# One core of a fused attention network: the order of key, value and query work inside a head group, and how GpSimd spreads its scaling and rope over the units

## The diff under test

The pieces get a new order: both query tiles are made a group ahead (targets g + 2 from the units 5 and 6), then the context pieces, and last "self" and "rem". The key transposes are spread over the units 2 to 5, where they stood in 4 and 5. GpSimd has one scaling step or two ropes in a unit, except unit 4 with a scaling step and a rope. The half-swapped product of the rope is one instruction over a view with its halves reversed, where it was two. Every scaling step has its own four columns of `rs`. Before the loop two pieces of the next group are made instead of one, and GpSimd scales and ropes the first query tile of the next group there.

```diff
-PIECES = ["q0", "q1", "self", "rem"] + [("ctx", i) for i in range((CT - 1) // 2)]
+PIECES = ["q0", "q1"] + [("ctx", i) for i in range((CT - 1) // 2)] + ["self", "rem"]
...
-JOBS_AT = [[("out", 0), ("out", 1), ("piece", 1)],
-           [("piece", 2), ("piece", 3), ("piece", 4)],
-           [("piece", 5), ("q", 0), ("piece", 6)],
-           [("piece", 7), ("piece", 8)],
-           [("piece", 9), ("kq", 5), ("kq", 4)],
-           [("kq", 1), ("kq", 2), ("kq", 3), ("q", 1)],
-           [("out", 2), ("out", 3)],
-           [("piece", 0)]]
+JOBS_AT = [[("out", 0), ("out", 1), ("piece", 2), ("q", 0)],
+           [("piece", 3), ("piece", 4)],
+           [("piece", 5), ("kq", 1), ("piece", 6)],
+           [("piece", 7), ("kq", 2), ("out", 2)],
+           [("piece", 8), ("kq", 3), ("piece", 9), ("q", 1)],
+           [("piece", 0), ("kq", 4), ("kq", 5)],
+           [("piece", 1)],
+           [("out", 3)]]
...
-PREP_SCALES = [(0,), (1,), (2,), (3,), (4, 5), (6, 7), (8, 9)]
-PREP_JOBS = [("piece", 0)] + [j for j in JOB_LIST if j[0] != "out"]
+SCALES = [(0,), (1,), (2, 3), (4, 5), (6, 7), (8, 9)]
...
+NEXT = [("piece", 0), ("piece", 1)]
+PREP_JOBS = [("piece", 0), ("piece", 1), ("piece", 2), ("piece", 3), ("piece", 4), ("q", 0), ("piece", 5), ("kq", 1),
+             ("piece", 6), ("piece", 7), ("kq", 2), ("piece", 8), ("piece", 9), ("kq", 3), ("q", 1), ("kq", 4), ("kq", 5)] + NEXT
+PREP_NORM = {("piece", 2): [(0,)], ("piece", 3): ["q00", "q01", (1,)], ("piece", 4): [(2, 3)], ("piece", 6): ["q10", (4, 5)],
+             ("piece", 7): ["q11"], ("piece", 8): [(6, 7)], ("kq", 3): [(8, 9), "k"]}
...
-POOL_AT = [["q00", "q01"], [(1,), "q10"], ["q11", (2, 3)], ["k", (4, 5)], [(6, 7), (8, 9)], [], [], [(0,)]]
-ROPES = [e for e in POOL_ORDER if isinstance(e, str)]
+POOL_AT = [["q10", "q11"], [(2, 3)], [(4, 5)], [(6, 7)], [(8, 9), "k"], [(0,)], ["q00", "q01"], [(1,)]]
+POOL_AHEAD = 5
+ROPES = ["q00", "q01", "q10", "q11", "k"]
...
-            return g + 2 if job == ("piece", 0) else g + 1
+            return g + 2 if job in NEXT else g + 1
...
-                    if u in (3, 6) and not last:
-                        turn_queries(u // 3 - 1, g + 1)
+                    if u in (1, 6) and not last:
+                        turn_queries(u // 6, g + 1)
...
-            pe.wait_ge(pc_copy, pieces_done(0, 1))
+            pe.wait_ge(pc_copy, pieces_done(1, 1))
...
-                step(pool.tensor_tensor(rot[:, 0, :, :], v, cs, ALU.mult))
-                pool.tensor_tensor(rot[:, 1, :, 0:64], v[:, :, 64:DH], sn[:, :, 0:64], ALU.mult)\
-                    .then_inc(pool_step, 1)
+                pool.tensor_tensor(rot[:, 0, :, :], v, cs, ALU.mult).then_inc(pool_step, 1)
                 steps[0] += 1
-                step(pool.tensor_tensor(rot[:, 1, :, 64:DH], v[:, :, 0:64], sn[:, :, 64:DH], ALU.mult))
+                step(pool.tensor_tensor(halves(rot[:, 1, :, :]), halves(v)[:, :, ::-1, :], halves(sn), ALU.mult))
                 pool.tensor_tensor(v, rot[:, 0, :, :], rot[:, 1, :, :], ALU.add).then_inc(rope_done, 1)
...
-                    to = g + 2 if u == UNITS - 1 else g + 1
+                    to = g + 2 if u >= POOL_AHEAD else g + 1
...
-            for ps in PREP_SCALES:
-                pieces(ps, 0, True)
+            for ps in SCALES:
+                scales(ps, 0).then_inc(rs_made, 1)
+            pieces((0,), 1)
+            rope("q00", 1)
             split_last(0, 0)
-            pieces((0,), 1)
+            rope("q01", 1)
+            pieces((1,), 1)
```

More of the change, by code:

```diff
@@ L66 @@
 EPS_LN, EPS_RMS, EPS_Q, EPS_Z = 1e-5, 1e-6, 1e-5, 1e-6
-PIECES = ["q0", "q1", "self", "rem"] + [("ctx", i) for i in range((CT - 1) // 2)]
+PIECES = ["q0", "q1"] + [("ctx", i) for i in range((CT - 1) // 2)] + ["self", "rem"]
 NP = len(PIECES)
 STAGES = 4
-KQ_STEPS = 5
-JOBS_AT = [[("out", 0), ("out", 1), ("piece", 1)],
-           [("piece", 2), ("piece", 3), ("piece", 4)],
-           [("piece", 5), ("q", 0), ("piece", 6)],
-           [("piece", 7), ("piece", 8)],
-           [("piece", 9), ("kq", 5), ("kq", 4)],
-           [("kq", 1), ("kq", 2), ("kq", 3), ("q", 1)],
-           [("out", 2), ("out", 3)],
-           [("piece", 0)]]
+KQ = [1, 2, 3, 4, 5]
@@ L85 @@
-PREP_JOBS = [("piece", 0)] + [j for j in JOB_LIST if j[0] != "out"]
+SCALES = [(0,), (1,), (2, 3), (4, 5), (6, 7), (8, 9)]
+assert [sum({"q0": REP, "q1": REP, "self": LT, "rem": 1}.get(PIECES[p], 2) for p in ps) for ps in SCALES[:-1]] == 5 * [REP]
+NEXT = [("piece", 0), ("piece", 1)]
+PREP_JOBS = [("piece", 0), ("piece", 1), ("piece", 2), ("piece", 3), ("piece", 4), ("q", 0), ("piece", 5), ("kq", 1),
+             ("piece", 6), ("piece", 7), ("kq", 2), ("piece", 8), ("piece", 9), ("kq", 3), ("q", 1), ("kq", 4), ("kq", 5)] + NEXT
@@ L88 @@
+PREP_NORM = {("piece", 2): [(0,)], ("piece", 3): ["q00", "q01", (1,)], ("piece", 4): [(2, 3)], ("piece", 6): ["q10", (4, 5)],
+             ("piece", 7): ["q11"], ("piece", 8): [(6, 7)], ("kq", 3): [(8, 9), "k"]}
 LAST_JOBS_AT = [[("mean", 1), ("out", 0), ("out", 1)], [("out", 2), ("out", 3)], [], [], [], [], [], []]
 TERNARY_AT = {1: 0, 2: 1, 3: 2}
-KQ_AT = {s: [j for j in PREP_JOBS if j[0] == "kq"].index(("kq", s)) for s in range(1, KQ_STEPS + 1)}
 KV_PIECES = [p for p in range(NP) if PIECES[p] not in ("q0", "q1")]
-POOL_ORDER = [0, "q00", "q01", 1, "q10", "q11", 2, "k", 3, 4, 5, 6, 7, 8, 9]
@@ L271, in build @@
         sq = sm("sq", [P, REP, DH], BF16)
-        ss = sm("ss", [P, 2 * REP + LT + CT], F32)
-        rs = sm("rs", [P, REP], F32)
+        ss = sm("ss", [P, len(SCALES) * REP], F32)
+        rs = sm("rs", [P, len(SCALES) * REP], F32)
         rot = sm("rot", [P, 2, 2, DH], F32)
@@ L397, in build @@
         turned_q = [sem(f"turned_q{lt}") for lt in range(LT)]
-        dve_step, act_step = sem("dve_step"), sem("act_step")
+        dve_step = sem("dve_step")
         lane_in, lane_sum, lane_tr, lane_tot, lane_b = (
@@ L520, in piece_rows, with scaled_rows @@
             return kr[:, piece_tile(p):piece_tile(p) + piece_slots(p), :]
+        def scaled_rows(ps):
+            n = sum(piece_slots(q) for q in ps)
+            v = piece_rows(ps[0]) if len(ps) == 1 else kr[:, piece_tile(ps[0]):piece_tile(ps[0]) + n, :]
+            at = squares_at(ps[0])
+            return v, rs[:, at:at + n], n
         def piece_tile(p):
@@ L541, in prep_bank, with prep_group @@
             return PREP_BANKS[prep_at[n] % len(PREP_BANKS)]
+        def prep_group(n):
+            return 1 if n >= len(PREP_JOBS) - len(NEXT) else 0
         def prep_user(n):
@@ L595, in unit_no, with halves @@
             return g * UNITS + u
+        def halves(t):
+            return t.rearrange("p t (h d) -> p t h d", h=2)
         def rope_operands(r):
@@ L609, in kq_done @@
         def kq_done(steps, g):
-            return g * KQ_STEPS + max(KQ_AT[s] for s in steps) + 1
+            return g * len(KQ) + max(KQ.index(s) for s in steps) + 1
         def v_done(p, g):
@@ L1567, in _ @@
                     wait_bank(pe, prep_user(n), 0)
-                to = 1 if n == len(PREP_JOBS) - 1 else 0
+                to = prep_group(n)
                 kinds[kind](i, to, to, prep_bank(n))
@@ L2032, in group, with norm @@
                         stats(0, 0, 1)
[L2034 to L2041, removed]
+            def norm(ps):
+                v, r, n = scaled_rows(ps)
+                dve.wait_ge(rs_made, SCALES.index(ps) + 1)
+                dve.tensor_tensor(v, v, r.unsqueeze(2).broadcast_to([P, n, DH]), ALU.mult).then_inc(pc_norm, len(ps))
             def rope(r):
@@ L2047, in rope @@
                 dve.tensor_tensor(rot[:, 0, :, :], v, cs, ALU.mult)
-                dve.tensor_tensor(rot[:, 1, :, 0:64], v[:, :, 64:DH], sn[:, :, 0:64], ALU.mult)
-                link(dve.tensor_tensor(rot[:, 1, :, 64:DH], v[:, :, 0:64], sn[:, :, 64:DH], ALU.mult))
+                link(dve.tensor_tensor(halves(rot[:, 1, :, :]), halves(v)[:, :, ::-1, :], halves(sn), ALU.mult))
                 dve.tensor_tensor(v, rot[:, 0, :, :], rot[:, 1, :, :], ALU.add).then_inc(rope_done, 1)
-            todo = [e for e in POOL_ORDER if isinstance(e, str) or e in [ps[-1] for ps in PREP_SCALES]]
             for n, (kind, i) in enumerate(PREP_JOBS):
@@ L2058, in _ @@
                     wo_lo_part(1)
-                to = 1 if n == len(PREP_JOBS) - 1 else 0
+                to = prep_group(n)
                 kinds[kind](i, to, to, prep_bank(n))
-                while kind == "piece" and todo and (isinstance(todo[0], str) or todo[0] < i):
-                    e = todo.pop(0)
+                for e in PREP_NORM.get((kind, i), []) if to == 0 else []:
                     rope(e) if isinstance(e, str) else norm(e)
-                if kind == "piece" and i == NP - 1:
-                    for e in todo:
-                        rope(e) if isinstance(e, str) else norm(e)
             for c in range(CHUNKS):
@@ L2116, in step, with scales, pieces @@
                 pool.wait_ge(pool_step, steps[0])
```

(14 more changed lines are left out.)

## The computation

```python
q = (x @ wq).reshape(B, L, NUM_HEADS, HEAD_DIM)
k = (x @ wk).reshape(B, L, NUM_KV_HEADS, HEAD_DIM)
v = (x @ wv).reshape(B, L, NUM_KV_HEADS, HEAD_DIM)
q = rms_norm(q, q_norm_w)
k = rms_norm(k, k_norm_w)
k_ctx = (h_ctx_kv @ wk_ctx).reshape(B, T, NUM_KV_HEADS, HEAD_DIM)
v_ctx = (h_ctx_kv @ wv_ctx).reshape(B, T, NUM_KV_HEADS, HEAD_DIM)
k_ctx = rms_norm(k_ctx, k_norm_w)
q = q * cos + rotate_half(q) * sin
k = k * cos + rotate_half(k) * sin
k_full = jnp.concatenate([k_ctx, k], axis=1)
...
scores = jnp.einsum('blhd,bmhd->bhlm', q, k_full) * scale + mask
probs = jax.nn.softmax(scores, axis=-1)
out = jnp.einsum('bhlm,bmhd->blhd', probs, v_full)
out = out.reshape(B, L, NUM_HEADS * HEAD_DIM)
return out @ wo
```

## Baseline

| what | value |
|---|---|
| median of three runs | 1248.82 us (1246.52 to 1251.42) |
| the profiled execution's own time | 1247.73 us |
| its span | 1245.9 us |
| TensorE busy (PE) | 1151.2 us, 92% of the span |
| VectorE busy (DVE) | 1015.7 us, 82% |
| ScalarE busy (ACT) | 816.6 us, 66% |
| GpSimd busy (POOL) | 839.9 us, 67% |
| largest shares of the chain that ended last | POOL 38%, PE 32%, DVE 15% |

### Its profile

The page is one execution under the profiler, slowest core; times in us unless marked ns, Lnnn a source line. Parts: engine busy times, 40 slices in busy tenths (PEclk is TensorE's granted clock), DMA queues, the critical chain, the costliest instruction groups (busy, mean ns, idle before and its releaser), DMA issues.

```text
span 1245.9 us, 30134 instructions
## 1 busy us (share of the span) xinstructions
PE 1151.2 (92%) x11339; PEld 884.8 (71%) x11339; DVE 1015.7 (82%) x1950; ACT 816.6 (66%) x1897; POOL 839.9 (67%) x1004
## 2 busy tenths in 40 slices
PE   4988799999999999999999999999999986668898
PEld 3876477877778787777777777778778665336556
DVE  6676788988898888988888989889888887996752
ACT  4665577777767777777777777777777644347441
POOL 4984587786969596876869696877869532761132
PEclk9989899999999999999999999999999999889899
DMA  9990568877987869698779878677787998241053
GB/s 270 282 208 26 119 149 170 155 157 169 188 171 160 164 140 170 153 198 177 148 164 156 170 142 177 140 162 153 156 171 150 185 186 247 43 73 22 1 85 85
DMA packets 603889, 188.19 MB, mean 151 GB/s; under 512 B 581312, under 2 KB 596816, under 8 KB 603488
## 3 DMA queue, kind: packets, MB, share of 16 engines
q1 hardware_dynamic: 602720, 182.85, 70.9%
q0 software_dynamic: 1024, 3.42, 1.0%
HBM read 32.72 MB, written 8.26 MB: 33 GB/s over the span
## 4 chain that ended last, share of the span: by engine, by line
POOL 38%; PE 32%; DVE 15%; issue 5%; DMA 4%; ACT 3%; SPq 2%; POOLq 0%; DVEq 0%; ACTq 0%
PE PS L1337 6%; PE PS L1339 6%; PE PS L1338 6%; POOL rs L2124 5%; POOL rot L2138 5%; POOL ph L2151 4%; DVE mx L1898 4%; POOL kr L2130 4%; POOL rs L2123 3%; POOL pl L2154 3%; POOL qr L2143 3%; PE PS L1509 3%; POOL rot L2142 3%; PE PS L1505 2%; PE PS L1506 2%
## 5 line engine op out<-in xcount | busy, mean ns | idle before, releaser
L1898 DVE TENSOR_REDUCE mx<-PS 128x1 f32<-128x512 f32 (+2 forms) x512 | 294.2, 619 | 103.8 <-PE PS L1339 103.4
L1505 PE MATMUL PS<-v_h,pT_h 128*128 128x129 f16 (+1 forms) x1856 | 224.8, 221 | 0.9 <-ACT o_s L1587 0.8
L1506 PE MATMUL PS<-v_l,pT_h 128*128 128x128 f16 (+1 forms) x1856 | 224.7, 220 | 0.0
L2151 POOL CAST ph<-pr_end 128x705 f16<-128x705 f32 (+1 forms) x128 | 113.4, 886 | 144.5 <-ACT pr_end L1683 144.5
L1918 DVE TENSOR_TENSOR pl<-pr,ph 128x1024 f16<-128x1024 f32 x128 | 192.1, 1501 | 0.0
L1337 PE MATMUL PS<-kT_h,qT_h 128*128 128x512 f16 (+2 forms) x512 | 181.6, 355 | 7.6 <-ACT pr L1683 6.3
L1505 PEld LDWEIGHTS PS<-v_h,pT_h 128*128 128x128 f16 (+1 forms) x1856 | 182.3, 98 | 4.2 <-DMA pT_h<-ph 0.9
L1506 PEld LDWEIGHTS PS<-v_l,pT_h 128*128 128x128 f16 (+1 forms) x1856 | 182.4, 98 | 2.5
L1339 PE MATMUL PS<-kT_h,qT_l 128*128 128x512 f16 (+2 forms) x512 | 180.8, 353 | 0.0
L1338 PE MATMUL PS<-kT_l,qT_h 128*128 128x512 f16 (+2 forms) x512 | 180.8, 353 | 0.0
L1683 ACT ACTIVATE pr<-PS,nb 128x1024 f32<-128x1024 f32 x128 | 143.8, 1123 | 54.7 <-DVE nb L1906 54.7
(11 more groups left out here) (291 smaller groups left out, 2907.5 us busy)
## 6 DMA issues: line engine op xcount, KB each, us to landing
stage<-in_ctxT SPq DMA_DIRECT2D x8, 800.5 KB, 8.2
weights_kept<-relay SPq DMA_DIRECT2D x30, 128.0 KB, 2.3
ctx_kept<-ctx SPq DMA_DIRECT2D x4, 800.5 KB, 10.7
ctx<-ctx_kept SPq DMA_DIRECT2D x8, 400.2 KB, 4.2
relay<-in_w_lanes SPq DMA_DIRECT2D x14, 204.9 KB, 3.6
stage<-in_wq SPq DMA_DIRECT2D x4, 512.0 KB, 4.8
relay<-in_wo SPq DMA_DIRECT2D x4, 512.0 KB, 4.2
pT_h<-ph SPq DMA_TRANSPOSE x128, 3.8
```

What stands on the lines that cost most here:

```text
L1505: mm(PS[:, OB, 0:DH + 1], pT_h[0:rows, slot, t, :], v_h[0:rows, par, v, :], start=t == 0, stop=False)
L1506: mm(PS[:, OB, 0:DH], pT_h[0:rows, slot, t, :], v_l[0:rows, par, v, :], start=False, stop=False)
L1898: dve.reduce_max(mx[:, c:c + 1], PS[:, c, 0:cols(u % LT, c)], AX_X).then_inc(mx_part, 1)
L2151: pool.tensor_copy(ph[:, slot, HALF:LAST + w], pr_end[:, 0:BANK + w]).then_inc(pool_hi, 1)
```

## On the chip

Run time went up by 2.0%.

The changed kernel takes 1274.92 us (median; 1269.53 to 1277.75) where the kernel before takes 1250.12 us in the same comparison (the figure of the section on the kernel before, with one more execution). The ratio is 1.0196 with a 95% interval of 1.0151 to 1.0241: slower, by some 25 us. The profiled execution took 1276.57 us, with a span of 1274.8 us. It lies 1.7 us above the median of its kernel, and that of the kernel before (1247.73 us) lies 2.4 us under its own. So the two traces differ by 28.9 us where the medians differ by 24.8 us, and a difference of 2 or 3 us between two traces says little.

A forecast was written before the change was run, and what follows sets the result against it. The prediction took TensorE to bound the kernel, busy 99.41 of 100 us from 600 to 700 us. Its terms, 3 + 1 + 1 - 2 = 3 us less, gave 1246 us, between 1238 and 1253 us.

The forecast's parts named there:

- TensorE sets the time, and the change can only win back idle time: From 600 to 700 us TensorE is busy 99.41 of 100 us; no matmul goes, so only its idle time is winnable.
- 3 us from the waits of the key transposes for GpSimd: In the loop, key transposes wait 11 times for GpSimd's scaling, 3.5 us in all; spreading both should win 3 us.
- strongest way to a slower kernel: Keys' rope last in unit 4, transposes in unit 5: 0.6 us in 15 groups, 9 us; 0.09 for slower by over 0.5%.
- 1 us from the interleaved key transposes ahead of the loop: Ahead of the loop, key transposes interleaved with the pieces and fewer VectorE instructions should win an estimated 1 us.
- 2 us for the second query piece and GpSimd's earlier work ahead of the first split: Pipeline fill: ScalarE's extra query piece (1.6 us) and GpSimd's scaling and rope before the first split are charged 2 us.
- 1 us from the first gap of TensorE: First group, 180 to 210 us: TensorE idles 2.1 us, of which earlier query tiles should win back about 1 us.
- A rope in three products gives nothing by itself: One rope instruction less, five times a group, shortens an engine that has slack, so it gives nothing by itself.

## Afterwards

### Why the prediction was wrong

The prediction was 1246 us, between 1238 and 1253 us, with a chance of 0.09 for slower by over 0.5%; the kernel took 1274.92 us where the kernel before took 1250.12 us. "The loop" below is the stretch of the 16 groups on TensorE, from the last matmul of the first unit's product with the values to that of the last unit. The "lead" of a transpose is the time from its issue to TensorE's need of its result.

**The main cause is a shift of tiles by 64 bytes.** The change enlarges two small tiles, and everything behind them in the on-chip memory moves, the sources and targets of the DMA transposes among them. They started at multiples of 256 bytes and then 64 bytes past one. The median time from issue to landing went from 3.6 to 4.3 us for the low part of the probabilities and from 3.8 to 4.6 us for the high part. The loop took 923.5 us where it took 903.2 us, and TensorE waited 20.1 us in it for the transposes where it waited 9.2 us. With the old addresses alone put back the changed kernel took 1255.25 us, 19.7 us less; its loop took 907.2 us, with 6.8 us of these waits. With a pad of 64 bytes alone the kernel before took 1258.00 us, 7.5 us more.

The Trainium skill ("DMA: Bandwidth & Descriptors", section "How a descriptor splits into AXI transactions") states, by the vendor's account, that a descriptor that doesn't start at a multiple of 256 bytes has its first transaction start at the boundary below, and pays for bytes that it doesn't use. The traces agree in direction: 16% of the 256-byte packets took over 20 ns where 3% did. They don't show a cost on each packet, as the median stayed at 18 ns.

**In the changed kernel the shift meets shorter leads.** Two output projections were moved out of unit 6, one to unit 3 and one to unit 7, so TensorE reaches the low part of the probabilities in units 6 and 7 with 5.0 and 4.2 us behind the issue of its transpose, where it was 6.4 and 5.6 us. In groups 2 to 13 the mean landing of the low part is then 4.8 us in unit 6 and 4.4 us in unit 7, so that it came late in 5 and in 7 of the 12 groups. With the old addresses and leads as short as these it came late once in the 24 units. With both projections put back alone the changed kernel took 1260.04 us, 14.9 us less. The converse shows that the short leads are no cause by themselves: with one projection moved to unit 3 in the kernel before, the time stayed (1250.71 us). With the pad as well it took 1263.04 us, where the pad alone took 1258.00 us. That the two do more together than apart is likely from these, but the intervals of the times leave room for a plain sum.

The steps of the prediction, one by one:

- *TensorE sets the time, and the change can only win back idle time.* The first half is right. The second was the step that failed: a kernel with 0.59 us of idle time in 100 us has little to win, but all the more to lose. The sum had no term for transfers that come later, which put their cost at nothing; the idle time of TensorE in the loop went from 20.9 to 36.8 us, and 10.9 us of this are waits for the transposes. The product with the values can't start before its transposes have landed, and the prediction looked neither at their leads nor at the two lines that change tile sizes.
- *3 us from the waits of the key transposes for GpSimd.* Missed, with the wrong sign. In the whole loop TensorE waited 4.5 us for GpSimd's work on the keys before and 9.2 us after, 6.7 us of it for the rope of the keys that now comes last in unit 4. The prediction named this as its strongest way to a slower kernel, with 9 us of such waits and some 1256 us in all. That rival came true in size and still explains only a small part of the 24.8 us: with the old addresses put back these waits stay (9.6 us), and the kernel takes 1255.25 us.
- *1 us from the interleaved key transposes ahead of the loop.* Missed, with the wrong sign. TensorE takes its work in order. Each early transpose waits for ScalarE's squares, GpSimd's scale and VectorE's product of a piece that was made just before, and holds up the pieces behind it. These waits were 10.4 us where they had been 3.3 us, and the first scores came 8.8 us later, of which the second query piece is 2.4 us. With that order alone put back the kernel took 1267.35 us, 7.6 us less.
- *2 us for the second query piece and GpSimd's earlier work ahead of the first split.* Right in size, but by luck, as the sum was made of ScalarE's and GpSimd's time. What cost was TensorE: the two query pieces' matmuls start from 134.7 to 139.2 us where those of the one started from 128.2 to 130.3 us, 2.4 us more, both at a granted clock of 0.52 to 0.53, which is nearly all at 1.2 GHz, behind stretches in which TensorE waited. GpSimd's scaling and rope were done before ScalarE had the last part of the first unit ready, and the first split came 5.4 us after the first scores in both kernels. The second unit's split came 2.0 us later (12.8 us behind the first scores where it was 10.8 us), but from the first scores to the last matmul of the first product with the values it took 15.4 us where it took 16.3 us.
- *1 us from the first gap of TensorE.* From 180 to 210 us TensorE was busy 27.15 us where it was busy 27.88 us, so it was not won. As the windows hold other work after an 11 us delay, this says little more.
- *A rope in three products gives nothing by itself.* Right, though not for the reason given: it was to be hidden by slack, and the rope is no shorter, 3014 against 3012 ns.

The parts overlap and don't add: the old addresses give 19.7 us, the projections 14.9 us, the order ahead of the loop 7.6 us, projections and order together 20.5 us, and the whole loss is 24.8 us. Faster landings and longer leads are two remedies for the same waits, but no run has both. GpSimd's work has a share too: with its rope left out of the loop the changed kernel took 1264.44 us, 10.5 us less, in one execution and at the new addresses; this was not taken apart. Left open are also: whether it is the source or the target of a transpose whose address matters, as the shift moved both and other tiles with them; offsets other than 0 and 64 bytes, of which none was run for the probabilities; and group 14, which took 58.3 us before, 64.5 us after and 60.7 us with the old addresses, of which the last 2.4 us were not taken apart.

### What to carry to other kernels

When a diff changes the size of any tile, even one of a few bytes, work out which tiles behind it move, and measure before giving up a start at a multiple of 256 bytes for the sources and targets of DMA transposes; 64 bytes past one is the only other place that was tried here. Where TensorE has no idle time, list for each unit how long before its use each transfer is issued and how long it takes to land; moving work away from that stretch is free only as long as the lead stays longer than the landing. In a pipeline's fill, an instruction that waits for the others belongs behind all independent work of its in-order engine, not between it.

### What the runs showed of the hardware

- A pad of 64 bytes ahead of the transposes' tiles took the kernel from 1250.5 to 1258.0 us, with the same instructions: the transfer queue's share of 300 to 900 us went from 80.4% to 90.4%, with the packets' number and bytes as good as the same.
- Packet by packet the slower transposes show in a tail and not in the median: from 300 to 900 us packets of 256 bytes took 18 ns at the median with and without the pad; at the ninth decile they took 18 ns without it and 29 ns with it.
- On GpSimd one product over 128x256 elements through a view with reversed halves took 983 ns, two products over 128x128 each took 476 + 578 = 1054 ns. The product ahead of it took 1017 ns where it took 1129 ns and the sum behind it 1014 ns where it took 829 ns, so nothing was left of the difference over the whole rope.
